# Scan masks read from PSUM, and the accumulators cleared by ScalarE, in a two-layer graph kernel

## What was changed

In each GAT layer ScalarE copies the three masks into PSUM banks 4 to 6 (as f32), behind its last copy of the layer's table and ahead of its digits. The scans of the softmax of the two GAT layers take their mask from there; the first attention's scans and the instructions that carry over between rows, or that pick the ends, keep the SBUF masks. The clear of the accumulators moves from VectorE to ScalarE, as seven copies of `W4` times zero into banks 0 to 6, ahead of the copy of the weights; so `W4` is set to zero once by GpSimd at the start.

```diff
--- before.py
+++ after.py
@@ -73,7 +73,7 @@
     PPS = SUP // 2
     UNIT = 2 * TPR
     UNITS = T // UNIT
-    NCONST, N_E_IN, N_W_IN = 13, 13, 23
+    NCONST, N_E_IN, N_W_IN = 14, 13, 23
     MSGS = NSUP + 3
     SLOTS = 8
     AL_PART = [0, 1, 2, 2, 3, 3, 3]
@@ -454,6 +454,7 @@
             c.did(pool.memset(tri[:, :], 1.0))
             c.did(pool.memset(ones[:, :], 1.0))
             c.did(pool.memset(minus[:, :], -1.0))
+            c.did(pool.memset(W4[:, :], 0.0))
             c.did(pool.memset(al[:, :, :], 0.0))
             c.did(pool.memset(ncol[:, :, :], 0.0))
             c.did(pool.iota(iota[:, :], [[1, 2 * P]], base=0, channel_multiplier=0, allow_small_or_imprecise_dtypes=True))
@@ -717,6 +718,10 @@
                         act.wait_ge(S("lo_abs"), 2 * i + (l * UNITS + h + 1))
                         act.activation(oh16[h][:, :], oh16[h][:, :], ACT.Relu, bias=ones[:, 0:1], scale=-1.0).then_inc(S("lo_oh"), 1)
 
+                act.wait_ge(S("hw"), NG * (l + 1))
+                for i, m in enumerate((cont, contn, pen)):
+                    a = act.activation(bank(4 + i)[0:Q, :], m[:, :], ACT.Copy)
+                a.then_inc(S("masks"), 1)
                 digits(0, True)
                 with act.Fori(1, UNITS // 2) as i:
                     digits(i, False)
@@ -731,6 +736,10 @@
                 act.wait_ge(S("elm"), 1 + l)
                 act.activation(scan_tile(1), scan_tile(1), ACT.Exp).then_inc(S("exp"), 1)
                 act.wait_ge(S("wT"), H * (l + 1))
+                for i in range(7):
+                    n = min(512, NWP - i * 512)
+                    a = act.activation(bank(i)[:, 0:n], W4[:, 0:n], ACT.Copy, scale=0.0)
+                a.then_inc(S("cleared"), 1)
                 for n in range(0, NSUP, SLOTS):
                     if n > 0:
                         act.wait_ge(S("msg"), l * MSGS + n)
@@ -1131,20 +1140,20 @@
 
             SUM, MAX = (ALU.mult, ALU.add), (ALU.add, ALU.max)
 
-            def running_sum(n, tile, data):
-                scans(n, tile, cont[:, :], data, 0.0, SUM)
+            def running_sum(n, tile, data, mask=cont[:, :]):
+                scans(n, tile, mask, data, 0.0, SUM)
                 carry_over(n, tile, pre[:, :], rowf[0:n, 0, :], 0.0, SUM, False)
 
-            def running_max(n, tile, data):
-                scans(n, tile, pen[:, :], data, -BIG, MAX)
+            def running_max(n, tile, data, mask=pen[:, :]):
+                scans(n, tile, mask, data, -BIG, MAX)
                 carry_over(n, tile, prepen[:, :], rowf[0:n, 1, :], -BIG, MAX, False)
 
-            def from_ends(n, tile, data):
+            def from_ends(n, tile, data, mask=contn[:, :]):
 
                 for h in range(n):
                     c.did(v.scalar_tensor_tensor(tile[:, h, :], contn[:, :], 1.0, data(h), ALU.is_lt, ALU.mult))
                 c.wait()
-                scans(n, tile, contn[:, :], lambda h: tile[:, h, :], 0.0, SUM, True)
+                scans(n, tile, mask, lambda h: tile[:, h, :], 0.0, SUM, True)
                 carry_over(n, tile, post[:, :], rowf[0:n, 2, :], 0.0, SUM, True)
 
             def group(g):
@@ -1591,7 +1600,9 @@
                 v.wait_ge(S("start_in"), 16 * (l + 1))
                 V8 = scan_tile(2, 2).rearrange("p h c -> p (h c)").rearrange("p (c h) -> p c h", h=H2)
                 AD, L, X, M = (scan_tile(i) for i in range(4))
-                running_sum(H2, scan_tile(0, 2), lambda h: V8[:, :, h])
+                v.wait_ge(S("masks"), l + 1)
+                going, backing, penal = (bank(4 + i)[0:Q, :] for i in range(3))
+                running_sum(H2, scan_tile(0, 2), lambda h: V8[:, :, h], going)
                 for h in range(H):
                     v.wait_ge(S("xT"), l * H + h + 1)
                     i = v.tensor_tensor(X[:, h, :], bank(h)[0:Q, :], AD[:, h, :], ALU.add)
@@ -1603,19 +1614,18 @@
                 v.wait_ge(S("ael_in"), 16 * (l + 1))
                 step(v.tensor_tensor(X, X, M, ALU.add))
                 step(v.scalar_tensor_tensor(X, X, 0.2, X, ALU.mult, ALU.max))
-                running_max(H, AD, lambda h: X[:, h, :])
-                from_ends(H, M, lambda h: AD[:, h, :])
+                running_max(H, AD, lambda h: X[:, h, :], penal)
+                from_ends(H, M, lambda h: AD[:, h, :], backing)
                 step(v.tensor_tensor(M, M, L, ALU.max))
                 v.tensor_tensor(X, X, M, ALU.subtract).then_inc(S("xm"), 1)
                 v.tensor_tensor(L, L, M, ALU.subtract).then_inc(S("elm"), 1)
                 v.wait_ge(S("exp"), 2 + 2 * l)
-                running_sum(H, AD, lambda h: X[:, h, :])
+                running_sum(H, AD, lambda h: X[:, h, :], going)
                 for h in range(H):
                     v.wait_ge(S("wb"), 1 + l * H + h + 1)
                     v.tensor_copy(aT[:, :, h].rearrange("p (q k) -> p k q", k=TPR),
                                   bank(h)[:, 0:T].rearrange("p (k q) -> p k q", k=TPR)).then_inc(S("wT"), 1)
                 v.wait_ge(S("wT"), H * (l + 1))
-                v.memset(acc, 0.0).then_inc(S("cleared"), 1)
                 v.wait_ge(S("exp"), 3 + 2 * l)
                 ends = scan_tile(2, 2).rearrange("p h c -> p (h c)").rearrange("p (c h) -> p h c", h=H2)
                 c.did(v.tensor_copy(ends[:, 0:H, :], AD))
```

## The program it belongs to

```python
def gat_conv(x, src, dst, edge_attr, W, att_src, att_dst, W_edge, att_edge, bias):
    ...
    h = (x @ W).reshape(n, HEADS, C)
    a_src = (h * att_src).sum(-1)
    a_dst = (h * att_dst).sum(-1)
    ...
    alpha = jax.nn.leaky_relu(a_src[src] + a_dst[dst] + a_edge, 0.2)
    m = jax.lax.stop_gradient(jax.ops.segment_max(alpha, dst, n))
    alpha = jnp.exp(alpha - m[dst])
    s = jax.ops.segment_sum(alpha, dst, n)
    alpha = alpha / (s[dst] + 1e-16)
    out = jax.ops.segment_sum(alpha[:, :, None] * h[src], dst, n)
    return out.reshape(n, H) + bias
```

## Baseline

| | before |
|---|---|
| median of three runs | 2312.75 us |
| profiled execution, its span | 2317.61 us, 2315.9 us |
| GpSimd busy | 1410.7 us (61%) |
| VectorE busy | 1489.2 us (64%) |
| ScalarE busy | 704.1 us (30%) |
| shares of the chain: GpSimd, VectorE, ScalarE | 19%, 22%, 7% |
| the same by line: GpSimd's gathers L542 / scans L1126 | 9% / 2% |
| ScalarE's copy into PSUM, 128x512 (L738) | 0.60 us, 6 times |
| scan of 104x512 with mask `cont` (L1126) | 1.205 us, 33 times |
| clearing 128x3328 on VectorE (L1618) | 2.832 us, twice |

### One profiled run, no edit

How to read it: one execution, slowest core, us unless ns; L and a number is a source line. 1 busy time by engine, 2 the same in 40 slices (tenths; PEclk the granted TensorE clock), 3 DMA queues, 4 the chain that set the end, 5 groups by cost and what they waited for, 6 DMA issues and landing times.

```text
span 2315.9 us, 34948 instructions
## 1 busy us (share of the span) xinstructions
PE 1580.7 (68%) x10204; PEld 1166.8 (50%) x10205; DVE 1489.2 (64%) x3899; ACT 704.1 (30%) x1038; POOL 1410.7 (61%) x1448
## 2 busy tenths in 40 slices
PE   2895999999988279565660488855756515888553
PEld 1452444444444279364550477755655515777542
DVE  6652555445545795737997777744679887777445
ACT  1112333333333355366760000001667600000015
POOL 1006777777774440037777877777477787777770
PEclk9996999999999589676655799977566557999775
DMA  3664545555553666105552311111154524111111
GB/s 106 247 266 132 159 147 161 161 146 149 156 158 97 189 215 212 38 23 172 141 147 77 128 52 53 53 53 34 25 180 140 147 58 158 52 53 53 53 32 29
DMA packets 151340, 269.27 MB, mean 116 GB/s; under 512 B 29951, under 2 KB 97672, under 8 KB 142401
## 3 DMA queue, kind: packets, MB, share of 16 engines
q1 hardware_dynamic: 95328, 148.51, 19.8%
q0 software_dynamic: 51744, 112.80, 17.3%
q10 hardware_dynamic: 4178, 6.79, 1.2%
HBM read 191.17 MB, written 76.81 MB: 116 GB/s over the span
## 4 chain that ended last, share of the span: by engine, by line
PE 25%; DVE 22%; POOL 19%; DMA 13%; issue 11%; ACT 7%; SPq 2%; DVEq 0%; ACTq 0%; POOLq 0%
POOL ring L486 11%; PE ps L913 10%; POOL ring L542 9%; DMA src<-lo_d 4%; PE ps L928 4%; DVE ring L1631 3%; DVE weights L1565 3%; DVE node L1126 2%; DMA v_spill<-ring 2%; PE ps L801 2%; DMA ring<-kv_table,idx 2%; ACT oh L716 1%; DVE node L1101 1%; DVE wk L1642 1%; SPq L287 1%
## 5 line engine op out<-in xcount | busy, mean ns | idle before, releaser
L542 POOL DMA_INDIRECT ring<-row_table,idx x832 | 832.3, 1000 | 253.5 <-issue 248.7
L913 PE MATMUL ps<-ring,wk 128*128 128x128 f32 x3328 | 459.0, 295 | 190.1 <-DVE wk L1642 181.3
L913 PEld LDWEIGHTS ps<-ring,wk 128*128 128x128 f32 x3328 | 421.6, 204 | 227.3 <-issue 226.4
L486 POOL DMA_INDIRECT ring<-kv_table,idx x416 | 408.8, 983 | 128.9 <-issue 126.0
L1642 DVE TENSOR_SCALAR wk<-iota,relbT 128x256 f32<-128x256 f32 x832 | 276.9, 379 | 164.6 <-PE ps L913 161.3
L1033 PE MATMUL ps<-A,oh 128*128 128x100 bf16 x2496 | 203.7, 267 | 125.2 <-ACT oh L718 86.4
L1033 PEld LDWEIGHTS ps<-A,oh 128*128 128x128 bf16 x2496 | 184.2, 133 | 144.4 <-issue 65.0
L1417 DVE COPY ring<-ps 8x512 f32<-8x512 f32 x103 | 69.9, 679 | 202.5 <-PE ps L832 202.5
L738 ACT ACTIVATE ps<-weights 128x512 f32<-128x512 f32 (+1 forms) x8 | 4.2, 522 | 554.2 <-DVE ring L1631 535.4
L521 POOL DMA_INDIRECT starts_d<-nst,starti x50 | 50.9, 1018 | 189.2 <-DVE nst L1268 177.7
L1565 DVE TENSOR_REDUCE weights<-wk 128x800 f32 (+1 forms) x104 | 164.2, 1579 | 0.1
(11 more groups left out here) (272 smaller groups left out, 2308.8 us busy)
## 6 DMA issues: line engine op xcount, KB each, us to landing
v_spill<-ring SPq DMA_DIRECT2D x26, 1024.0 KB
ring<-v_spill SPq DMA_DIRECT2D x26, 1024.0 KB
src<-lo_d SPq DMA_DIRECT2D x104, 256.0 KB
kv_table<-ring SPq DMA_DIRECT2D x24, 1024.0 KB, 4.1
ring<-row_table,idx POOLq DMA_INDIRECT x832, 2.5
ring<-kv_table,idx POOLq DMA_INDIRECT x440, 2.9
starts_d<-node SPq DMA_DIRECT2D x2, 1664.0 KB
node<-starts_d ACTq DMA_DIRECT2D x2, 1664.0 KB
```

The source lines that it names most:

```text
L486: pool.indirect_dma_start(kv_buf[h][:, j, :], None, kv_table, bass.IndirectOffsetOnAxis(ap=idx[:, h * SUP + j:h * SUP + j + 1], axis=0)).t ...
L542: pool.indirect_dma_start(rows[:, s, j, :], None, row_table[l], bass.IndirectOffsetOnAxis(ap=idx[:, s * SUP + j:s * SUP + j + 1], axis=0)) ...
L913: mm = pe.matmul(acc[:, ds(block * P + half * P, P)], onehot[:, half * P:(half + 1) * P], row, start=False, stop=True, skip_group_check=True)
```

## Timing with the edit

Run time went down by 0.9%.

The changed kernel takes 2294.65 us (median of 4 runs, 2292.69 to 2294.87), the kernel before on the same occasions 2313.45 us (4 runs, 2312.33 to 2314.89): 18.8 us less, a ratio of 0.991 with a 95% interval of 0.9899 to 0.9922. The forecast was 2292 us.

The account below looks back on a forecast made before the run. GpSimd's gather issues were taken to set the end of both GAT layers, not VectorE; 2 x (7.7 for scans + 2.8 for the clear) = 21 us off gave 2292 us, 2286 to 2301 in 8 of 10 cases.

Parts of the forecast that it names:

- The forecast of 21 us: Both GAT layers: time off GpSimd's row of gather issues, 2 x (7.7 + 2.8) us, all of it on the path.
- Scans, forecast 7.7 us a layer: GAT softmax: scans with both operands in SBUF hold gather issues; a PSUM mask lets them pass, about 7.7 us a layer.
- The clear, forecast 2.3 to 3.4 us a layer: GAT softmax: clearing by ScalarE takes VectorE's 2.83 us out of the long hold; 2.3 to 3.4 us, say 2.8.
- The costs, forecast to vanish in VectorE's slack: ScalarE, each GAT layer: three mask copies, about 1.8 us, and seven clears, some 3.9 us, both falling into VectorE's slack.
- VectorE's own time in the softmax is slack, about 27 us a layer: GAT layers: gather issues end each message stage, so VectorE's softmax time counts only by slowing them; slack about 27 us.

## Review

### Why the prediction was right, and one size that was not

**The cause.** The kernel became 18.8 us faster because GpSimd's gather issues, a run of 416 in each GAT layer that sets the layer's end and is broken by one wait of 1.6 to 2.0 us alone, are no longer held by VectorE's scans and clear. The 832 issues took 832.3 us in sum before and take 811.7 us now, with the same 0.30 us between them, and the two runs of gathers became 20.9 us shorter. The forecast of 21 us went by this mechanism, and the measured time, 2294.65 us, lies 2.7 us above the 2292 us that were forecast.

**Scans, forecast 7.7 us a layer.** During scans with both operands in SBUF most issues took 1.9 us, beside scans with the mask in PSUM 0.94 us; the scans kept their length (1.205 and 1.202 us). With the masks alone moved to PSUM the first 208 issues of each layer, beside which the scans and the clear run, became 14.3 us shorter in sum; without 1.1 us that fell at the clear these are 6.6 us a layer, and the time became 9.5 us less. So the term was right in kind and somewhat too large: it was counted in the first layer, where the scans held eight issues, while in the second they held seven; and issues that pass the scans meet the next instruction that holds them at another moment. With f32 copies of the masks in SBUF in place of PSUM the scans held four issues in a row again (1.63, 1.93, 1.93 and 1.92 us), and the time fell only to 2309.78 us against 2315.66 us, about what the clear alone gives. The space of the operand does it, not its type.

The Trainium skill's page SBUF — State Buffer, section Who interferes with whom, says that a VectorE instruction with two SBUF inputs contends with a GpSimd instruction that reads SBUF, and that one with at most one SBUF input does not, outside the two-port modes. The scans agree with that (1.93 against 0.94 us an issue). Of such a conflict the page also says that the loser is blocked for the whole instruction; the trace agrees with that as far as its rows go, since the held issues begin 2.23 us apart, about the length of two scans (eight took 9.11 us).

**The clear, forecast 2.3 to 3.4 us a layer.** The issue beside it took 6.82 us before and takes 4.04 us now, 2.8 us less, which is the value the forecast settled on. With the clear alone moved to ScalarE the issues became 6.5 us shorter in sum, 3.2 a layer, and the time 7.7 us less; with the clear left on VectorE and only the masks moved, the long issue was there again (6.25 us). ScalarE's seven copies take 3.50 us; the issue beside them ends with VectorE's two copies (1291.20 against 1291.09 us), so no hold of their own is seen.

**The costs, forecast to vanish in VectorE's slack.** ScalarE's three mask copies take 1.76 us a layer. Its copy of the weights, now behind the clears, kept VectorE waiting for 0.17 us in each layer. Neither shows in the run of gathers.

**The step that was mis-sized: "VectorE's own time in the softmax is slack, about 27 us a layer".** By this step VectorE could end its softmax that much later at no cost; the size was taken from its waits for gathered rows at the end of a layer. Eight further scans a layer that hold no issue, 18 us of VectorE's time in all, should then have cost nothing; they cost about 11 us (0.9958 of the kernel before, against 0.991). VectorE's end of softmax also releases the return of two tables from HBM, 3.2 MB at some 400 GB/s. With the scans added this came 9 us later and fell on the landing of the last rows of the layer's first half, for which GpSimd waits before it goes on: 5.07 and 7.29 us where it had been 1.63 and 1.67 us. That the return is what delays these rows is read from the traces, where the gathers' queue moves 0.11 MB in 4 us beside such a return and 0.38 MB as it ends; no run moved the return alone. The change itself took time off VectorE there (its first message product starts 6.7 us earlier, 2.8 us of it from the earlier start of the layer), so the error did not touch the forecast. Had VectorE's own path set the end, the added scans would have cost the full 18 us, and the masks alone would have gained nothing.

### What to carry to other kernels

Where GpSimd issues a long run of indirect DMAs that sets the end, look at the length of single issues and at what VectorE does beside the long ones: here moving one operand of an instruction to PSUM paid although that instruction itself became no faster. A chain of waits can miss this, since a hand-over of 0.30 us that every issue has looks like a wait when something else ends within it; compare the idle time with that of the neighbours. Slack read from the last waits of a stage holds only as long as the later end of that engine starts no transfer that falls on somebody else's wait.

### What the runs showed of the hardware that was not expected

A clear of PSUM by VectorE, which reads and writes no SBUF tile, holds GpSimd's gather issues as a copy within SBUF does: an issue that started at 1292.28 us, 0.47 us into a clear of 2.83 us, did not end after its usual 0.94 us, before the first copy began, but at 1298.53 us, behind the clear and the two copies that followed at once. The clear wrote 128x3328 f32 in 2.83 us, 0.85 ns for an element of a partition, while a scan needs 1.205 us for 512, or 2.35 ns.

The page SBUF — State Buffer of the Trainium skill says, in its section Who interferes with whom, that a VectorE instruction with at most one SBUF input, outside the two-port modes, does not contend with GpSimd; for this clear the measurement decides. It also infers that `tensor_tensor` leaves descriptor generation alone; here an issue beside a sum of two SBUF tiles (line 1615, 2.35 us) took 1.89 us.

Short instructions with two SBUF operands hold little: beside those of the carry-over and of the picked ends (0.68 to 0.76 us each) an issue mostly took 1.03 us, and at most 1.31 us.
